# High and low parts of the weights and of the context made by GpSimd in SBUF, and half of the gelu's low parts taken off in the PSUM bank

## The diff under test

The 28 high and 28 low pieces move to GpSimd, which makes the low part by a subtraction in SBUF; TensorE's two matmuls a piece and ScalarE's two copies a piece go. Of the gelu's 32 low parts the 16 with odd j are now made by TensorE (`gelu_rest` takes the high part off in the bank) and copied out by ScalarE (`gelu_low`); both functions stood unused in the file before. VectorE keeps the 16 with even j. The orders of calls on all four engines are new. What a step waits for (the loads, the first `up`) is as before.

```diff
@@ -223,8 +223,7 @@
         ld_ctx, ld_rows, ld_tab, ld_mask, ld_c, ld_q, ld_kv, ld_o, ld_small, ld_w = (sem(f"ld_{x}") for x in (
             "ctx", "rows", "tab", "mask", "c", "q", "kv", "o", "small", "w"))
         rows_t, ctxT_hi_done, ctxT_lo_done = (sem(x) for x in ("rows_t", "ctxT_hi_done", "ctxT_lo_done"))
-        piece_hi, piece_out, piece_lo, minus_set, turn_out, ctxT_out = (sem(x) for x in (
-            "piece_hi", "piece_out", "piece_lo", "minus_set", "turn_out", "ctxT_out"))
+        piece_hi, piece_lo, minus_set, gelu_out = (sem(x) for x in ("piece_hi", "piece_lo", "minus_set", "gelu_out"))
         kv_out, kv_act, kv_dve, kn_done, kt_out, kt_hi, kt_lo = (sem(f"a_{x}") for x in (
             "kv_out", "kv_act", "kv_dve", "kn_done", "kt_out", "kt_hi", "kt_lo"))
         fp4_in, fp4_loaded, fp4_scaled, fp4_rounded, fp4_done, fp4_out, fp4_copied = (sem(x) for x in (
@@ -238,8 +237,8 @@
             "scored", "max_done", "bias_done", "exp_done", "prob_done"))
         probs_turned, probs_hi, probs_lo, read_out, attn_added = (sem(x) for x in (
             "probs_turned", "probs_hi", "probs_lo", "read_out", "attn_added"))
-        up_out, gelu_done, gelu_out, gelu_hi, down_out, ffn_added, bias_added = (sem(x) for x in (
-            "up_out", "gelu_done", "gelu_out", "gelu_hi", "down_out", "ffn_added", "bias_added"))
+        up_out, gelu_done, gelu_hi, down_out, ffn_added, bias_added = (sem(x) for x in (
+            "up_out", "gelu_done", "gelu_hi", "down_out", "ffn_added", "bias_added"))
         gelu_lo = [sem(f"gelu_lo{i}") for i in range(2)]
         mag_made, mag_max, base_set, mag_set = (sem(x) for x in ("mag_made", "mag_max", "base_set", "mag_set"))
...
-        def piece_bank(m):
-
-            k = PIECES[m][0]
-            early = p_h[m % 2][:].rearrange("p a b -> p (a b)")
-            late = (p_s if m % 2 else p_r)[:].rearrange("p a b -> p (a b)")
-            if k == "ctx":
-                return early[0:T].rearrange("p (b d) -> p b d", b=2)
-            if k in ("wc", "wkv"):
-                return early.rearrange("p (g d) -> p g d", g=NG)
-            return late.rearrange("p (b d) -> p b d", b=2) if k == "wo" else late
 
...
         @block.tensor
...
-            def piece_rest(m):
-                k, at = PIECES[m]
-                pe.wait_ge(piece_hi, m + 1)
-                pe.wait_ge(minus_set, 1)
-                part(pe, piece_lo, m - 1)
-                if m < WKV_LOW:
-                    pe.wait_ge(ld_rows, 32)
-                else:
-                    pe.wait_ge(attn_added, NB)
-                src, hi, _ = split(k, at)
-                rows = T if k == "ctx" else P
-                nc.tensor.matmul(piece_bank(m), sb["ident"][0:rows, 0:rows], src, start=True, stop=False)
-                nc.tensor.matmul(piece_bank(m), minus[0:rows, 0:rows], hi, start=False, stop=True).then_inc(piece_out, 1)
-
...
+            readout(4)
+            turn(1, 1)
+            turn_probs(6)
+            gelu_rest(0, 1)
+            readout(5)
             up(0, 3)
...
         @block.scalar
...
-            def piece_high(m):
-                k, at = PIECES[m]
-                act.wait_ge(*LOADED[k])
-                if k == "wo":
-                    act.wait_ge(attn_added, NB)
-                src, hi, _ = split(k, at)
-                nc.scalar.copy(hi, src).then_inc(piece_hi, 1)
-
-            def piece_low(m):
-                act.wait_ge(piece_out, m + 1)
-                nc.scalar.copy(split(*PIECES[m])[2], piece_bank(m)).then_inc(piece_lo, 1)
 
...
             gelu_high(0, 1)
+            probs_high(5)
+            gelu(0, 2)
+            gelu_high(0, 2)
+            probs_high(6)
+            gelu_low(0, 1)
             turn(1, 1)
...
         @block.gpsimd
...
+            def piece_high(m):
+                k, at = PIECES[m]
+                pool.wait_ge(*LOADED[k])
+                if k == "wo":
+                    pool.wait_ge(attn_added, NB)
+                src, hi, _ = split(k, at)
+                nc.gpsimd.tensor_copy(hi, src).then_inc(piece_hi, 1)
+
+            def piece_low(m):
+                pool.wait_ge(piece_hi, m + 1)
+                src, hi, lo = split(*PIECES[m])
+                nc.gpsimd.tensor_tensor(lo, src, hi, ALU.subtract).then_inc(piece_lo, 1)
 
...
             norm(0, 2)
+            piece_high(0)
+            piece_low(0)
             norm(0, 3)
             norm(0, 4)
             norm(0, 5)
             bias(0)
+            piece_high(1)
+            piece_low(1)
+            piece_high(2)
+            piece_high(3)
+            piece_low(2)
+            piece_low(3)
+            piece_high(4)
+            piece_high(5)
+            piece_high(6)
+            piece_low(4)
+            piece_low(5)
+            piece_low(6)
             norm(0, 6)
+            piece_high(7)
+            piece_low(7)
             bias(1)
+            norm(0, 7)
             bias(2)
-            backs()
-            table(0)
-            norm(0, 7)
+            norm(1, 0)
+            piece_high(8)
+            piece_low(8)
+            piece_high(9)
             bias(3)
-            table(1)
+            piece_low(9)
+            piece_high(10)
             bias(4)
-            add_bias(0)
-            norm(1, 0)
+            piece_low(10)
+            piece_high(11)
             bias(5)
+            piece_low(11)
             bias(6)
             bias(7)
+            backs()
+            add_bias(0)
+            piece_high(12)
+            mag_scale(0)
             norm(1, 1)
-            mag_scale(0)
             mag_scale(1)
             mag_scale(2)
+            norm(1, 2)
             mag_scale(3)
-            norm(1, 2)
             ctx_norm(0)
             norm(1, 3)
-            add_bias(1)
             norm(1, 4)
             norm(1, 5)
+            add_bias(1)
+            piece_low(12)
+            piece_high(13)
+            piece_low(13)
+            piece_high(14)
+            piece_low(14)
+            piece_high(15)
+            piece_low(15)
+            piece_high(16)
+            piece_high(17)
+            piece_high(18)
+            piece_high(19)
             add_bias(2)
+            piece_low(16)
+            piece_low(17)
             ctx_norm(1)
+            piece_low(18)
+            piece_low(19)
+            table(0)
+            table(1)
             add_bias(3)
             ctx_norm(2)
+            norm(1, 6)
             add_bias(4)
-            norm(1, 6)
+            ctx_norm(3)
+            ctx_norm(4)
+            piece_high(20)
+            norm(1, 7)
+            norm(2, 0)
+            norm(2, 1)
+            piece_low(20)
+            piece_high(21)
+            piece_low(21)
+            piece_high(22)
+            piece_high(23)
+            piece_high(24)
+            piece_high(25)
+            piece_high(26)
+            piece_low(22)
+            piece_low(23)
+            norm(2, 2)
+            piece_low(24)
+            ctx_norm(5)
             add_bias(5)
-            norm(2, 0)
-            norm(1, 7)
-            norm(2, 1)
-            ctx_norm(3)
-            norm(2, 2)
+            piece_high(27)
+            piece_low(25)
             add_bias(6)
-            ctx_norm(4)
             norm(2, 3)
+            piece_low(26)
+            piece_low(27)
             norm(2, 4)
-            ctx_norm(5)
-            add_bias(7)
             ctx_norm(6)
             norm(2, 5)
+            add_bias(7)
             norm(2, 6)
+            ctx_norm(7)
             norm(2, 7)
-            ctx_norm(7)
         @block.vector
...
+            attn_add(3)
+            gelu_low(0, 0)
             probs_low(4)
-            gelu_low(0, 0)
-            gelu_low(0, 1)
...
```

More of the change, by code:

```diff
@@ L490, in fp4_unturn @@
                 last.then_inc(fp4_out, 1)
[L492 to L502, removed]
             def turn_kt(u):
@@ L511, in _ @@
             turn_ctx(0)
+            fp4_turn(0, 1)
             turn_ctx(1)
-            fp4_turn(0, 1)
             turn(0, 0)
             turn(0, 1)
+            fp4_unturn(0, 0)
+            turn(0, 2)
+            fp4_unturn(0, 1)
             score(0)
[L517 to L522, removed]
+            fp4_turn(1, 0)
             turn(0, 3)
-            fp4_unturn(0, 1)
-            fp4_turn(1, 0)
             score(1)
+            fp4_turn(1, 1)
+            fp4_unturn(1, 0)
+            fp4_unturn(1, 1)
+            turn_probs(0)
+            fp4_turn(2, 0)
+            fp4_turn(2, 1)
             turn(0, 4)
-            fp4_turn(1, 1)
+            readout(0)
             score(2)
             turn(0, 5)
[L531 to L551, removed]
             fp4_unturn(2, 0)
             fp4_unturn(2, 1)
+            score(3)
             fp4_turn(3, 0)
-            score(6)
             fp4_turn(3, 1)
[L557 to L560, removed]
+            turn(0, 6)
             fp4_unturn(3, 0)
             fp4_unturn(3, 1)
+            turn_probs(1)
+            ctx_kv(0)
+            score(4)
+            readout(1)
```

(436 more changed lines are left out.)

441 lines of the change are left out of this document (108 added, 333 removed).

## The program it belongs to

```python
# layer 0: masked attention over the raw context, then an FFN with 4-bit weights
scores = einsum('bsd,bmd->bsm', h, ctx) / sqrt(D)          # h 8x256x256, ctx 8x64x256
x = x + softmax(where(mask, scores, -1e30)) @ ctx
x = x + gelu(h @ fp4(up) + up_bias) @ fp4(down) + down_bias   # 256 -> 1024 -> 256
# layer 1: attention of 16 heads, 4 kv heads, over context and causal self
q, k, v = h @ wq, h @ wk, h @ wv
k_ctx, v_ctx = ctx @ wk_ctx, ctx @ wv_ctx
x = x + attention(rope(rms(q)), [rms(k_ctx), rope(rms(k))], [v_ctx, v]) @ wo
# then an FFN whose weights take, per block of 64, the best of 16 trial scales
for s in SHRINKS:                                          # 16 values, 0.4 to 1.0
    deq = clip(round(wb / (base * s)), -15, 15) * (base * s)
    err[s] = sum((deq - wb) ** 2)                          # the s with the least err is kept
```

## Where the time went without the edit

| | |
|---|---|
| time, median of 3 runs | 900.82 us (899.53 to 904.87) |
| the profiled execution | 903.7 us, span 901.5 us |
| granted TensorE clock, mean | 0.912 |
| busy, VectorE (DVE) | 790.3 us, 88% |
| busy, TensorE (PE) | 730.7 us, 81% |
| busy, ScalarE (ACT) | 716.2 us, 79% |
| busy, GpSimd (POOL) | 433.2 us, 48% |

### Its profile

One profiled execution on the slowest core, in us unless ns is written; L12 is line 12 of the kernel. 1 busy time (PEld: TensorE's weight loads), 2 busy tenths in 40 slices (PEclk: granted clock), 3 DMA queues, 4 the chain that ended last, 5 costly groups with the idle time before them and its releaser, 6 DMA issues. The chain is left out here.

```text
span 901.5 us, 19517 instructions
## 1 busy us (share of the span) xinstructions
PE 730.7 (81%) x5980; PEld 522.0 (58%) x5980; DVE 790.3 (88%) x1826; ACT 716.2 (79%) x2233; POOL 433.2 (48%) x855
## 2 busy tenths in 40 slices
PE   2774796589537899999999999999999866357997
PEld 2432574445314677777777777777777645235665
DVE  4799889888976899999999999999999958977664
ACT  2562799999936999999999999999999966234442
POOL 5632550264417666666666666666666610452000
PEclk9595896999758999999999999999999979579999
DMA  9412000011040554544544545444444572000001
GB/s 253 153 47 94 1 1 1 1 41 55 0 93 19 81 86 80 81 84 82 84 88 81 90 81 81 81 81 80 83 81 83 87 160 55 0 1 14 12 24 48
DMA packets 171206, 59.67 MB, mean 66 GB/s; under 512 B 155488, under 2 KB 169056, under 8 KB 170848
## 3 DMA queue, kind: packets, MB, share of 16 engines
q1 hardware_dynamic: 168176, 55.68, 31.4%
q10 hardware_dynamic: 2928, 2.75, 1.1%
HBM read 16.46 MB, written 2.10 MB: 21 GB/s over the span
## 5 line engine op out<-in xcount | busy, mean ns | idle before, releaser
L1947 ACT ACTIVATE c_p_s<-c_p_s,c_nbias,c_qrms 128x192 f32<-128x192 f32 (+1 forms) x256 | 213.4, 1121 | 0.5 <-POOL c_nbias L2065 0.5
L1947 ACT ACTIVATION_READ_ACCUMULATOR c_p_s<-c_p_s,c_nbias,c_qrms 128x1 f32 x256 | 171.0, 786 | 0.0
L1960 ACT ACTIVATE c_parts<-c_p_s,c_rinv 128x192 bf16<-128x192 f32 (+1 forms) x256 | 164.7, 1051 | 6.5 <-DMA c_pT<-c_parts 6.4
L112 ACT ACTIVATE off<-off,back 128x512 f32<-128x512 f32 x128 | 131.1, 1046 | 1.7 <-DVE off L105 1.6
L98 ACT ACTIVATE near<-mag,fifteen 128x512 uint8<-128x512 f32 x128 | 130.6, 1043 | 0.0
L1919 ACT ACTIVATE c_junk<-c_p_q 128x128 bf16<-128x128 f32 x256 | 105.1, 870 | 21.0 <-PE c_p_q L1801 21.0
L2140 DVE SCALAR_TENSOR_TENSOR c_parts<-c_p_s,c_rinv,c_parts 128x192 bf16<-128x192 f32 (+1 forms) x256 | 110.7, 474 | 6.8 <-ACT c_parts L1960 6.8
L2122 DVE TENSOR_REDUCE c_smax<-c_p_s 128x1 f32<-128x192 f32 (+1 forms) x256 | 95.1, 411 | 8.2 <-PE c_p_s L1850 8.2
L1850 PE MATMUL c_p_s<-c_kT,c_qT_hi 128*128 128x128 bf16 (+1 forms) x512 | 101.0, 248 | 0.0
L2065 POOL TENSOR_TENSOR c_nbias<-c_smax,c_qrms 128x2 f32<-128x2 f32 x128 | 25.2, 197 | 157.7 <-DVE c_smax L2122 157.7
L1919 ACT ACTIVATION_READ_ACCUMULATOR c_junk<-c_p_q 128x1 f32 x256 | 99.1, 798 | 0.0
(11 more groups left out here) (257 smaller groups left out, 2814.1 us busy)
## 6 DMA issues: line engine op xcount, KB each, us to landing
X<-in_x ACTq DMA_DIRECT2D x4, 512.0 KB, 11.5
a_stage_f<-in_wq SPq DMA_DIRECT2D x1, 2048.0 KB, 7.5
a_stage_f<-in_wo SPq DMA_DIRECT2D x1, 2048.0 KB, 8.4
c_pT<-c_parts SPq DMA_TRANSPOSE x128, 3.3
out<-X SPq DMA_DIRECT2D x8, 256.0 KB, 2.5
a_stage_f<-in_up SPq DMA_DIRECT2D x2, 512.0 KB, 8.9
a_stage_f<-in_down SPq DMA_DIRECT2D x2, 512.0 KB, 12.7
mag<-in_w_fc SPq DMA_DIRECT2D x1, 1024.0 KB, 15.1
```

Of the source, the lines that this page charges most:

```text
L112: self.nc.scalar.activation(self.off(n), self.off(n), ACT.Square, bias=self.sb["back"][:, x:x + 1], scale=float(SHRINKS[x])).then_inc(self ...
L1947: last = nc.scalar.activation(s, s, ACT.Exp, bias=nbias[:, n % 4, t:t + 1], scale=qrms[:, 2 * j + i, t:t + 1], accum_out=rsum[:, n % 4, t: ...
L1960: last = nc.scalar.activation(parts[:, j % 2, i, at], p_s[n % 3][:, at], ACT.Copy, scale=rinv[:, n % 4, t:t + 1])
```

## Timing with the edit

New time over old: 1.0185, so slower.

The kernel became slower: 918.13 us (median of 4 runs, 916.83 to 918.33) against 900.17 us of the kernel before on the same chip, a ratio of 1.0185 (95% interval 1.0149 to 1.0222). The profiled execution took 918.33 us, its span is 916.5 us.

A forecast was written before the change was run, and what follows sets the result against it. ScalarE was taken to bound the first block from 110 to 250 us, VectorE close behind; the first stage stays level, the second shortens by 6 to 11 us, later blocks start earlier: 900.8 - 8 = 893 us, range 884 to 904.

The forecast's parts named there:

- GpSimd stays under 75% busy: First block: GpSimd gets all 56 pieces, some 70 us on top of 107 us in 250, staying under 75% busy.
- VectorE's floor falls from 125 to 114 us: First block, 110 to 250 us: 16 gelu subtractions leave VectorE, 11 us, so its busy time falls from 125 to 114.
- ScalarE loses a net 6 us in the second stage: First block, 110 to 250 us: ScalarE drops 16 us of piece copies and gains 10 us of gelu copies.
- second stage: First block from 110 to 250 us, bounded by ScalarE with VectorE close behind; expected shorter by 6 to 11 us.
- The gelu split as a part of the gain: First block, 110 to 250 us: 16 gelu subtractions, 11 us, leave VectorE; 16 copies, 10 us, go to ScalarE.
- the fall of both floors: First block, 110 to 250 us: busy time falls from 135 to 129 us on ScalarE, 125 to 114 on VectorE.
- The first stage about level: First block up to 110 us, no engine full: its length stays about the same, as VectorE's work there is not cut.
- The strongest way to be slower: First stage: in-order GpSimd pieces delay norms, softmax biases and the up projection; a dozen 1.5 us delays, 18 us, giving 911.
- twelfth piece: First stage: the last of twelve GpSimd pieces that the first up projection waits for.

## Afterwards

### Why the prediction was wrong

I forecast 893 us (884 to 904) and measured 918.

**The main cause.** The loss is the sum of two costs of like size, the pieces on GpSimd and the new order of calls, with a smaller one from the gelu split. The gain that the change was good for was there: with GpSimd's pieces replaced by memsets, the three other engines in the order of before and no gelu split, the kernel took 0.9924 of the time before (893.1 us). From there to the changed kernel, 1.0185, there are two ways that were measured. With the order of before the real pieces cost 1.6% (14 us), then the split 0.2%, then the new order 0.8% (7 us). Or, with memsets, the split costs 0.7%, then the new order 1.1% (10 us), then the real pieces 0.8% (7 us). Each of these steps is known to about 0.5%. The three depend on each other: without the split the new order cost 2.3%. So a single one cannot be named as the cause of all.

How the pieces cost time is seen: while one of them read SBUF, a VectorE operation with two SBUF operands waited, and the other way round. The memsets remove the reads and half of the pieces' length together, so the 1.6% and the 0.8% hold for both. How the new order costs time is seen only in part. It puts TensorE, and half of the scores, behind the fp4 quantisation; but with the order of before up to the first up projection the kernel still took 913.9 us, which the noise does not tell from 918. So how much of the order's cost that wait is, and where the rest arises, stays open.

**"GpSimd stays under 75% busy", so its work is free: this step failed first.** The share was right: 165.0 of 276.7 us, 60%. The pieces' own time was near: 62 us, where the prediction had some 70. But the effect of GpSimd's operations on the engine beside it was put at nothing without a reason. The search's distance on VectorE, with two SBUF operands, rose from a mean of 703 to 801 ns with only the pieces moved, and single ones from 0.68 to 1.6 us; the sum with one operand stayed at 0.67 us, the gelu subtraction out of PSUM at 0.68 us. VectorE's busy time in the block rose by 11 us, 215.3 to 226.6, and fell back by 12 us when the pieces became memsets. The pieces on GpSimd also delay its norms of the context's keys, and what that cost beside the longer operations is not shown. The Trainium skill, "SBUF — State Buffer", section "SBUF: two separate sides", says that the port pair which VectorE and GpSimd share is "an exclusive lock, not a bandwidth split", and that a VectorE operation with two SBUF inputs is held only against a GpSimd operation that reads SBUF. The traces of this case agree: a distance that started 0.09 us behind a 1.15 us piece took 1.61 us, and two distances, the first beside a 0.52 us memset, took 1.26 us together.

**"VectorE's floor falls from 125 to 114 us": wrong.** Between the first rounding and the last sum of the search VectorE had 130.2 us of work before and 128.5 after. Over the whole block it had 215.3 us before; less 11 us of subtractions that is 204, and the changed kernel shows 225.2. The 21 us between are longer operations. With memsets for the pieces it is 213.3 us, so 12 of them came with the pieces. Of the other 9, most came with the new order: both parts in the order of before, with memsets, have 207.0 us. A possible reason, not tested by itself, is that in the new order GpSimd's other operations meet VectorE's two-operand ones more often.

**"ScalarE loses a net 6 us in the second stage", that of the search: about right in size, without effect.** Its work went from 138.7 to 133.9 us. But the stage got longer, 144.9 to 149.3 us: ScalarE's idle time rose from 6.2 to 15.4 us, as it waited on TensorE for the next up projection (5.7 us; 1.8 before), for the next transposed rows (3.9 us; 0.8 before) and on other hand-overs. A floor sets the time only while the orders of the other engines keep that engine fed. In the kernel before they did, to 96%.

**The gelu split as a part of the gain: wrong sign in the order of before.** It takes 11 us from VectorE and gives 10 us to ScalarE, the engine that I had just named as the bound. Alone, on the kernel before, it cost 7 us. In the new order, where VectorE's operations are longer, it pays: undoing it in the changed kernel made the time 927 us. The forecast counted the fall of both floors, though ScalarE's fell by the copies alone and the split raised it again.

**"The first stage about level": wrong by 17 us.** The forecast looked at the work of VectorE there, which was not cut, and put the new order at nothing. TensorE's wait for the fp4 steps grew from 4.1 to 34.8 us, the last score was masked at 101.4 us instead of 88.9, the first up projection began at 101.4 instead of 91.8, the search at 127.4 instead of 110.6. With the order of before and both other parts kept, the search began at 113.4 us; with the new order and memsets for the pieces, at 118.5 us. So either alone delays it by 3 and 8 us, and both together by 17: VectorE's fp4 steps, which the new order puts TensorE behind, are the ones that the pieces lengthen. The forecast went by which operations moved between engines and not by which calls moved past a wait.

**The strongest way to be slower, 911 us by held-up norms and a late twelfth piece: right in direction, not shown in mechanism.** The twelfth low piece ended near 99.5 us and the first up projection followed the last score at 101.4 us, so the piece did not set it. In the second stage of the changed kernel TensorE waited for GpSimd's layer norms for 1.7 us in all. One hold-up of that kind is there: TensorE stood 17.9 us for the normalised context keys, 2.3 us before. With memsets for the pieces it still stood 18.0 us, so here it does not come from the pieces' length; with only the pieces moved and the order of before it stood 11.6 us, and 8.1 us with memsets in their place. What it costs in the end was not measured.

### What to carry to other kernels

Before work is moved to an idle GpSimd, list what VectorE runs beside it. Here VectorE's operations with two SBUF operands queued with GpSimd's operations that read SBUF, and VectorE's work grew by 11 us in 215. A part that takes from one engine and gives to the one that bounds the stage has a price even when the sum of the work is equal. And when a diff reorders calls on in-order engines, read first which call now stands behind a wait; here the new order cost 0.8 to 1.1%, the real pieces 0.8 to 1.6%.

### What the runs showed of the hardware that was not expected

- A GpSimd subtraction with two SBUF inputs (64 or 128x512 to bf16) took 1.15 to 1.18 us alone and about 2.1 us where it alternated with VectorE's two-operand operations, which went from 1.22 to 2.1 us at the same time: the two engines ran in turns.
- A GpSimd memset of 128x512 bf16 took 0.52 us, and beside it VectorE's two-operand operations kept their length.
- A sign stood in the trace before: of 64 distances the median was 682 ns and the longest 1459 ns. A maximum twice the median, on an operation of fixed size, was here such a wait. The longest began 0.36 us behind a GpSimd addition of 1.27 us with two SBUF inputs (view of the line, then the two in the timeline):

```profile
L105 DVE SCALAR_TENSOR_TENSOR off<-mag,near x64: 658/682/1459, 111.5 to 253.0; 128x512 f32<-128x512 f32 x64
148.57 1.27 POOL L1211 TENSOR_TENSOR a_xb<-X,down_b 128x512 f32<-128x512 f32 x1 [14.95 <-DVE X L1399]
148.93 1.46 DVE L105 SCALAR_TENSOR_TENSOR off<-mag,near 128x512 f32<-128x512 f32 x1 [0.44 <-ACT near L98]
```
